# First loads, the change of phase and VectorE's order of passes rearranged in a fused recurrent-attention and FP4 feed-forward kernel

**Trace summary.** The page is one execution under the profiler, slowest core; times in us unless marked ns, Lnnn a source line. Parts: engine busy times, 40 slices in busy tenths (PEclk is TensorE's granted clock), DMA queues, the critical chain, the costliest instruction groups (busy, mean ns, idle before and its releaser), DMA issues.

```text
span 1656.5 us, 26465 instructions; the slowest of 8 cores (1643.8 to 1656.5 us)
## 1 busy us (share of the span) xinstructions
PE 1468.5 (89%) x7488; PEld 692.0 (42%) x7488; DVE 1158.2 (70%) x1852; ACT 733.1 (44%) x1210; POOL 999.5 (60%) x675
## 2 busy tenths in 40 slices
PE   0488888887887749999999999999999999999997
PEld 0133333333333314454445444544444444444443
DVE  1487877787883437777777777777777777777764
ACT  3266556666555414443444344434443444343221
POOL 3366656566665436676667666756775676666443
PEclk9899999999999979999999999999999999999999
DMA  9986686897884494455444544554455445544432
GB/s 173 230 224 187 194 212 177 214 217 182 212 209 96 92 166 102 95 105 120 88 95 107 119 88 95 109 117 89 94 111 115 91 94 110 114 92 91 89 75 53
DMA packets 400369, 217.02 MB, mean 131 GB/s; under 512 B 341344, under 2 KB 375136, under 8 KB 399712
## 3 DMA queue, kind: packets, MB, share of 16 engines
q1 hardware_dynamic: 388736, 198.55, 53.7%
q0 software_dynamic: 2272, 8.39, 3.6%
q10 hardware_dynamic: 9216, 8.39, 1.6%
HBM read 110.15 MB, written 47.97 MB: 95 GB/s over the span
## 4 chain that ended last, share of the span: by engine, by line
PE 62%; DVE 11%; issue 8%; DMA 6%; ACT 5%; POOL 4%; SPq 4%; ACTq 0%; DVEq 0%; POOLq 0%
PE psGU L714 36%; PE psD L690 18%; PE psGU L742 6%; DVE Y L358 4%; POOL O L384 3%; DVE Y L360 3%; DVE bscale L340 2%; SPq L450 2%; ACT expo L957 2%; DMA X<-x 2%; DMA xqf<-O 1%; ACT xqf L904 1%; PE psGU L768 1%; DMA qfm_d<-qst 1%; PE psGU L744 1%
## 5 line engine op out<-in xcount | busy, mean ns | idle before, releaser
L384 POOL TENSOR_TENSOR O<-Y,bscale 128x768 bf16<-128x768 f32 (+1 forms) x196 | 367.9, 1877 | 308.0 <-DVE Y L360 308.0
L376 ACT ACTIVATE psC<-Y 128x512 f32<-128x512 f32 (+1 forms) x392 | 218.5, 574 | 501.6 <-POOL Y L367 325.4
L367 POOL TENSOR_TENSOR Y<-Y,brs 128x1024 f32<-128x1024 f32 (+1 forms) x127 | 237.0, 1866 | 265.7 <-DVE brs L351 262.7
L714 PE MATMUL psGU<-wgT_q,xqf 128*128 128x512 bf16 (+1 forms) x1536 | 338.9, 364 | 28.3 <-DMA xqf<-O 18.7
L714 PE MATMUL psGU<-wuT_q,xqf 128*128 128x512 bf16 (+1 forms) x1536 | 336.1, 362 | 0.0
L690 PE MATMUL psD<-wdT_q,hqfm 128*128 128x512 bf16 x1408 | 326.1, 380 | 1.5 <-DMA hqfm<-O 1.5
L360 DVE SCALAR_TENSOR_TENSOR Y<-psC,Y 128x512 f32<-128x512 f32 (+1 forms) x392 | 260.5, 665 | 41.6 <-DVE Y L358 0.9
L358 DVE SCALAR_TENSOR_TENSOR Y<-psC,Y 128x512 f32<-128x512 f32 (+1 forms) x392 | 257.1, 656 | 43.5 <-ACT psC L376 39.5
L714 PEld LDWEIGHTS psGU<-wgT_q,xqf 128*128 128x128 bf16 x1536 | 149.4, 98 | 184.0 <-issue 32.9
L714 PEld LDWEIGHTS psGU<-wuT_q,xqf 128*128 128x128 bf16 x1536 | 150.6, 98 | 154.9 <-issue 1.7
L690 PEld LDWEIGHTS psD<-wdT_q,hqfm 128*128 128x128 bf16 x1408 | 135.4, 98 | 154.4 <-issue 3.5
(11 more groups left out here) (70 smaller groups left out, 1312.9 us busy)
## 6 DMA issues: line engine op xcount, KB each, us to landing
X<-x SPq DMA_DIRECT2D x63, 512.0 KB, 4.8
out<-X SPq DMA_DIRECT2D x32, 512.0 KB, 2.7
W<-wg SPq DMA_DIRECT2D x22, 512.0 KB, 5.0
W<-wu SPq DMA_DIRECT2D x22, 512.0 KB, 5.8
xhc<-xnfm_d SPq DMA_DIRECT2D x64, 128.5 KB, 2.7
W<-wd SPq DMA_DIRECT2D x16, 512.0 KB, 6.8
qfm_d<-qst ACTq DMA_DIRECT2D x64, 128.0 KB, 3.4
xnfm_d<-xnfm SPq DMA_DIRECT2D x8, 1024.0 KB, 6.3
```

The source lines that it names most:

```text
L367: g.sig(g.e.tensor_tensor(yv(n)[:, 0:width].rearrange("p (b k) -> p b k", k=16), src.rearrange("p (b k) -> p b k", k=16), brs[:, n % 2, 0: ...
L376: a.sig(a.e.activation(c[:, 0:w], yv(n)[:, lo:lo + w], AF.Abs, scale=SHIFT), s_abs)
L384: g.sig(g.e.tensor_tensor(O[:, n % 3, 0:width].rearrange("p (b k) -> p b k", k=16), yv(n)[:, 0:width].rearrange("p (b k) -> p b k", k=16), ...
L714: ins = e.matmul(psGU[:, 2 * pr + k, 0:cw], xqfm[j % 2][:, kc, :], w[:, kc, c0:c0 + cw], start=(kc == 0), stop=(kc == KC - 1))
```

**Old kernel.**

- time, median of 3: 1655.79 us (1655.72 to 1663.39)
- the profiled execution, slowest core: 1658.06 us, its span 1656.5 us
- busy in the span: PE 1468.5, DVE 1158.2, POOL 999.5, ACT 733.1 us

**Reference program.**

```python
xn = layernorm(x)                                   # x: 16 x 2048 x 1024, f32
q = elu(xn @ Wq.T) + 1 ; k = elu(xn @ Wk.T) + 1 ; v = xn @ Wv.T      # 16 heads of 64
kv_state = einsum('bhnd,bhne->bhde', k, v) ; k_state = k.sum(axis=2)
attn_out = einsum('bhnd,bhde->bhne', q, kv_state) / max(q . k_state, 1e-6)
local = 3-tap convolution of xn along the sequence, per channel
s = (attn_out + local) @ Wp.T + bp

def fp4_quant_dequant(t):                           # blocks of 16 on the last axis
    scale = max(max|block| / 6, 1e-12)
    return nearest_of(GRID, |t / scale|) * sign(t) * scale
fp4_linear(a, w) = fp4_quant_dequant(a) @ fp4_quant_dequant(w).T
h = silu(fp4_linear(xn, w_gate)) * fp4_linear(xn, w_up)              # 2816 wide
out = x + s * silu(fp4_linear(h, w_down))
```

**Patch.** Five things. (1) `wq` blocks 2 and 3 are loaded once group 0 has been transposed, not before; `wv` is loaded at units 5 and 6. (2) The first 16 units are the q of groups 0 and 1, and the k and v of both groups follow; the layernorm of groups 1 and 2 is placed anew (`sums_at`, `stats_at`, `norm_at`, `turn_at`). (3) In the quantization jobs of phase 1, VectorE has the maximum between the two grid passes of the first half, and the scale pass and the elu of the next unit between those of the second half; the reciprocal comes after. (4) In the last group the transposed reads of the quantized down weight (`turn_wd`) lie later and the conv stores lie after the loads. (5) At the change of phase three of those reads come ahead of the transposes of the first hidden tile, the others are spread out to the next tile, and the four loads of `wp` are spread too.

```diff
     def unit(u):
         g_, l = u // UPG, u % UPG
-        if g_ in (0, NG - 1):
+        if u < 2 * UPG:
+            if u < 16:
+                return "q", u, 0, u // 8
+            return "kkvv"[u % 4], (u - 16) // 4, u % 2, (u - 16) // 16
+        if g_ == NG - 1:
...
+    sums_at, stats_at, norm_at, turn_at = {}, {}, {}, {}
+    for i in range(4, NT):
+        g_, k = i // 4, i % 4
+        if g_ == 1:
+            u0, at = 0, ((0, 1, 3, 4), (1, 4), (2, 3, 5, 6), (2, 3, 5, 6))
+        elif g_ == 2:
+            u0, at = UPG, ((0, 2, 11, 13), (3, 14), (9, 10, 16, 17), (10, 11, 17, 18))
+        else:
+            u0, at = (g_ - 1) * UPG, ((0, 2, 9, 11), (3, 12), (5, 6, 14, 15), (6, 7, 15, 16))
...
-                    y.wait_ge(s_u, UPG * (g_ - 1))
+                    y.wait_ge(s_u, last_of_group[g_ - 2] + 1)
... sync_prog, last group
-                    if l in (10, 12, 14, 16):
-                        turn_wd(l - 10)
...
-                    if l % 3 == 2:
-                        q = l // 3
-                        store_loc(q)
-                        if q + 2 < CLEAD:
-                            load_xhc(q + 2)
+                    if l % 3 == 2 and l // 3 + 2 < CLEAD:
+                        load_xhc(l // 3 + 2)
+                    if l in (11, 14, 17, 20):
+                        turn_wd((l - 11) // 3 * 2)
+                    if l % 3 == 0 and l:
+                        store_loc(l // 3 - 1)
+            store_loc(CLEAD - 1)
... sync_prog, phase 2
+            for gk in (8, 10, 12):
+                turn_wd(gk)
             for j in range(NT + 1):
                 if j:
                     turn_h(j - 1, 2)
+                if j == 1:
+                    turn_wd(20)
                 if j < NT:
                     load_loc(j)
                     turn_h(j, 0)
-                    if j == 0:
-                        for gk in (8, 10, 12):
-                            turn_wd(gk)
                     if j + 1 < NT:
                         n = job_x(j + 1)
                         y.wait_ge(s_out, n + 1)
                         if j >= 1:
                             y.wait_ge(s_gu, NH * j)
                         y.sig(e.dma_start_transpose(out=xqfm[(j + 1) % 2][:], in_=O[:, n % 3, :]), s_ot[n % 3])
+                    if j == 0:
+                        turn_wd(14)
...
                     turn_h(j, 1)
                     if j == 0:
-                        for gk in range(14, DC, 2):
-                            turn_wd(gk)
+                        turn_wd(16)
...
+                    if j == 0:
+                        turn_wd(18)
... vector_prog
             def first_half(n):
-                if 0 <= n - 2 < NJ1:
-                    job_grid(v, n - 2, 0, width_of(n - 2), psC1)
+                grid1(n - 2, 0, 0)
                 if n < NJ1:
                     w_max(n)
-
-            def second_half(n):
-                if 0 <= n - 2 < NJ1:
-                    job_grid(v, n - 2, 1, width_of(n - 2), psC1)
+                grid1(n - 2, 0, 1)
+
+            def second_half(n, k):
+                grid1(n - 2, 1, k)
                 if n < NJ1:
-                    job_scales(v, n, width_of(n))
+                    if k:
+                        job_recip(v, n, width_of(n))
+                    else:
+                        job_scale(v, n, width_of(n))
...
             for u in range(NU):
-                kind, i, h = unit(u)
+                for n in unit_slots.get(u - 1, []):
+                    second_half(n, 0)
+                kind, i, h, _ = unit(u)
...
                     v.sig(e.scalar_tensor_tensor(dst, expo[:, m % 2, :], 1.0, ubank(u), ALU.min, ALU.max), s_kq)
+                for n in unit_slots.get(u - 1, []):
+                    second_half(n, 1)
                 for n in unit_slots.get(u, []):
                     first_half(n)
-                for n in unit_slots.get(u - 1, []):
-                    second_half(n)
... gpsimd_prog
             load_blocks(wq, wqT_d, 2, 4, s_wq[1])
             stats(1)
+            slot(1)
+
+            for k in range(2):
+                g.wait_ge(s_tx[k], 2)
             for k in (2, 3):
                 load_blocks(wq, wqT_d, 2 * k, 2 * k + 2, s_wq[k])
-            slot(1)
-            g.wait_ge(s_xn, 4)
+            slot(2)
             for k in range(2):
                 load_blocks(wk, wkT_d, k, k + 1, s_wk[k])
-            slot(2)
-            for k in range(2):
-                load_blocks(wv, wvT_d, k, k + 1, s_wv[k])
...
+                if u in (5, 6):
+                    load_blocks(wv, wvT_d, u - 5, u - 4, s_wv[u - 5])
...
-                        for k in range(4):
-                            load_rows(wp, wpT_d, k, s_wp)
+                        load_rows(wp, wpT_d, 0, s_wp)
```

More of the change, by code:

```diff
@@ L141, in unit @@
         g_, l = u // UPG, u % UPG
-        if g_ in (0, NG - 1):
+        if u < 2 * UPG:
[3 more added lines that the diff above has]
+        if g_ == NG - 1:
             if l < 8:
-                return "q", l, 0
-            return "kkvv"[(l - 8) % 4], 4 * g_ + (l - 8) // 4, l % 2
+                return "q", 8 * g_ + l, 0, g_
+            return "kkvv"[(l - 8) % 4], 4 * g_ + (l - 8) // 4, l % 2, g_
         i, r = l // 6, l % 6
-        return ("q", 2 * i + r // 3, 0) if r % 3 == 0 else ("kv"[r % 3 - 1], 4 * g_ + i, r // 3)
+        return ("q", 8 * g_ + 2 * i + r // 3, 0, g_) if r % 3 == 0 else ("kv"[r % 3 - 1], 4 * g_ + i, r // 3, g_)
     kq_before = [0] * (NU + 1)
     v_before = [0] * (NU + 1)
-    last_of = {}
+    first_of_group, last_of_group, last_of = {}, {}, {}
     for u in range(NU):
-        kind, i, h = unit(u)
+        kind, i, h, g_ = unit(u)
         kq_before[u + 1] = kq_before[u] + (kind != "v")
@@ L157, in build_program @@
         last_of[kind, i] = u
-    def states_after(u):
-        return [i for i in range(max(0, 4 * (u // UPG) - 1), 4 * (u // UPG) + 4) if last_of["v", i] + 2 == u]
+        last_of_group[g_] = u
+        first_of_group.setdefault(g_, u)
+    states_after = {last_of["v", i] + 2: i for i in range(NT - 1)}
+    sums_at, stats_at, norm_at, turn_at = {}, {}, {}, {}
[7 more added lines that the diff above has]
+            u0, at = (g_ - 1) * UPG, ((0, 2, 9, 11), (3, 12), (5, 6, 14, 15), (6, 7, 15, 16))
+        sums_at.setdefault(u0 + at[0][k], []).append(i)
+        norm_at.setdefault(u0 + at[2][k], []).append(i)
+        turn_at.setdefault(u0 + at[3][k], []).append(i)
+        if k % 2:
+            stats_at.setdefault(u0 + at[1][k // 2], []).append(i // 2)
     order = []
@@ L229, in build_program @@
         s_sc = sem("s_sc")
+        s_sg = sem("s_sg")
         s_rcp = sem("s_rcp")
@@ L341, in job_max, with job_scale, job_recip @@
                                     apply_absolute_value=True), s_red)
+        def job_scale(v, n, width):
+            nb = width // 16
+            v.wait_ge(s_red, n + 1)
+            v.sig(v.e.tensor_scalar(bs(n, nb), bs(n, nb), 1.0 / 6.0, 1e-12, ALU.mult, ALU.max), s_sg)
+        def job_recip(v, n, width):
+            nb = width // 16
+            v.wait_ge(s_sg, n + 1)
+            if n >= 2:
+                v.wait_ge(s_y, n - 1)
+            v.sig(v.e.reciprocal(brs[:, n % 2, 0:nb], bs(n, nb)), s_rcp)
         def job_scales(v, n, width):
@@ L353, in job_grid, with grid_pass @@
         def job_grid(v, n, h, width, c):
+            grid_pass(v, n, h, width, c, 0)
+            grid_pass(v, n, h, width, c, 1)
+        def grid_pass(v, n, h, width, c, k):
             lo, w = hw_of(width, h)
             y = yv(n)[:, lo:lo + w]
[L357 to L360, removed]
+            if k == 0:
+                v.wait_ge(s_abs, 2 * n + h + 1)
+            else:
+                v.wait_ge(s_t, 2 * n + h + 1)
+            v.sig(v.e.scalar_tensor_tensor(y, c[:, 0:w], GRID, y, ALU.max, ALU.subtract), s_q if k else s_t)
         def job_product(g, n, src, width):
@@ L525, in sync_prog @@
                 g_, l = u // UPG, u % UPG
[L526 to L533, removed]
+                for k in turn_at.get(u, []):
+                    turn_xn(k)
+                    if nload < NT + 2:
+                        load_x(nload)
+                        nload += 1
+                if g_ + 1 < NG and l == 20:
+                    store_xn(g_ + 1)
                 for n in unit_slots.get(u, []):
@@ L648, in tensor_prog @@
             for u in range(NU):
-                g_, l = u // UPG, u % UPG
-                kind, i, h = unit(u)
+                kind, i, h, g_ = unit(u)
                 xg = xnfm[g_ % 2]
@@ L655, in tensor_prog @@
                     t.wait_ge(s_ve, v_before[b + 1])
-                if l == 0:
+                if u == first_of_group[g_]:
                     for k in range(2):
@@ L659, in tensor_prog @@
                 if kind == "q":
-                    if g_ == 0 and l % 2 == 0:
-                        t.wait_ge(s_wq[l // 2], 1)
+                    if g_ == 0 and i % 2 == 0:
+                        t.wait_ge(s_wq[i // 2], 1)
```

(52 more changed lines are left out.)

**Effect.** New time over old: 1.0434, so slower.

The changed kernel is slower: 1730.07 us median (1723.04 to 1740.69) against 1658.49 us, a ratio of 1.0434 with a 95% interval of 1.0367 to 1.0500. In some executions, whatever the kernel, the cores of one die have a lower granted clock and take longer (up to 1896 us); the ratios leave these out. The profiled execution took 1725.84 us, with a span of 1724.3 us on its slowest core against 1656.5 us: 67.8 us more.

The account below looks back on a forecast made before the run. TensorE was taken as almost always busy from 610 us, so gains had to come from the first 96 us, phase 1's rate or the change of phase: 1655.8 - 14 - 17 + 11 = 1636 us, 1615 to 1656 in 8 of 10.

Parts of the forecast that it names:

- The start gains 14 us: First 96 us: with half of wq held back the first matmul starts near 30 us, not 51.9; 14 of 22 us counted.
- The wait for psC1 costs 34 us at most, and 11 once waits for the exponential have absorbed it: Phase 1 jobs: VectorE waits 0.79 us for psC1's refill, net 0.5 us a job, 34 us over 69 jobs; 11 counted lost.
- Three dependent gaps of 0.1 us go from each job: Phase 1, VectorE: each quantization job loses three dependent gaps of about 0.1 us, 0.3 us in all.
- 15 us are gained at the change of phase, and 2 in the last group: Change of phase: three reads earlier, the rest later, against TensorE's 18.7 us stand, 15 us; last group's conv loads, 2 us.
- The strongest way to the other side: Whole kernel: psC1 wait costs its full 34 us, start gives only 7 as wk and wv come late; 1668 us; slower 0.08.

**Why the prediction was wrong.**

The main causes, with their numbers. The changed kernel took 1730.1 us against 1658.5 (ratio 1.0434). Two parts of the change made it slower, one by 2.5% and one by 0.7 to 1.6%. First, VectorE's maximum was moved between the two grid passes of a job's first half. It had covered the time in which ScalarE refills the one-bank buffer psC1 for the second half; now VectorE idles there, 0.80 us in some four jobs of five. Alone in the kernel before, the new order of VectorE made 1705.4 us (ratio 1.025), and moving the maximum back behind the passes, nothing else, took that to 1667.0 us (ratio 1.0015). Second, wv was loaded during the sixth and the seventh unit of matmuls, across the transposes that the ninth unit needs. With the load behind them the changed kernel went from a ratio of 1.0434 to 1.0275. With VectorE's order put back the same repair took it from 1684 us (two executions) to 1672.8 us (ratio 1.0054).

**The start gains 14 us.** This step failed, in sign. The start lost 35.6 us by the 17th unit (from 101.87 to 137.51 us), and 29.2 us still with VectorE's order put back (131.07). The prediction read rightly that a transpose had hung 21.65 us while weights came in, and that the first matmul could come near 30 us (29.70). It named wq as what came in; wq's last loads were in flight for part of that time, and wk for all of it (issued at 25.93 and 26.5 us, landed 19.2 and 23.7 us later). It failed to ask the same of the new transposes: tiles 4 to 7 are now turned at 63 to 87 us, the last of them right behind the second load of wv. That one took 32.8 us beside wv, and 3.5 us with wv held back. The prediction treated the weights' bytes as the price, and took as a sign of it a pause of 7.54 us ahead of the eighth unit, which was a wait for VectorE's elu; the price was that transpose and casting load (f32 in memory, bf16 on the chip, issued by GpSimd) slow each other, down to 102 GB/s for all that was in flight. On this the Trainium skill, "DMA: Bandwidth & Descriptors", section "Queues, rings and completion order", says that each DMA engine takes turns between its queues a packet at a time. The trace agrees in one stretch, with 267 packets of the casting queue against 245 of the other from 26 to 36 us of the kernel before. It does not in others, with 220 against 510 from 36 to 47 us and 200 against 1,864 from 86 to 115 us after the change. There the measurement decides, and taking turns is not shown to explain the hang.

The early first matmul was also worth less than the 22 us by which it moved. VectorE's first elu stands in its list behind the jobs that run ahead of the units, and those waited for W, a block of feed-forward weights. VectorE's timeline after:

```profile
46.17 1.22 DVE L364 TENSOR_REDUCE bscale<-W 128x64 f32<-128x1024 f32 x1 [5.91 <-DMA W<-wd]
...
51.67 0.69 DVE L869 SCALAR_TENSOR_TENSOR qst<-expo,psR 128x512 bf16<-128x512 bf16 x1 [0.94 <-ACT expo L1012]
```

Four units filled the four banks by 40 us, and the fifth started at 52.62, when the first elu had freed a bank: about where the first unit had started before (51.89). With VectorE's order put back and wv held back the ninth unit came at 88.70 us against 82.31 before, so what is left of the new start costs time.

**The wait for psC1 costs 34 us at most, and 11 once waits for the exponential have absorbed it.** The mechanism was right and its size in the trace too: 0.80 us a wait, forecast 0.79. The absorption was the step that failed. The order cost 41 us (1705.4 us alone; 1725.8 to 1684.6 when put back), above even the 34 named as the bound. The 90 us of waits for the exponential were not slack that a wait elsewhere could use up. Between 160 and 500 us 42.8 of their 47.0 us fall where ScalarE is at a layernorm, a few jobs in each group, while a psC1 wait of 0.80 us falls in 36 of 46 jobs; so the old waits stayed, 0.87 us a job against 0.94. And the delay went on down the loop: ScalarE stood at its |y| for 132.8 us between 160 and 500 us instead of 102.6, GpSimd's product came later, and VectorE then waited 12.7 us for it. Neither was in the sum.

**Three dependent gaps of 0.1 us go from each job.** They do, and somewhat more: two dependent passes start 0.79 us apart and two independent operations 0.60. But the kernel with the maximum behind both passes also closes two of the three and took the same time as before (1.0015, interval 0.9983 to 1.0047), so closing them bought nothing that could be measured.

**15 us are gained at the change of phase, and 2 in the last group.** The 18.7 us wait did go, and came back as others: TensorE's pauses between the first gate-and-up matmul and wp were 2.73, 1.13, 3.82 and 18.71 us before and 2.73, 1.81, 3.13, 6.63 and 7.98 us after, 26.4 against 22.3 in all. The program issues the transposes of wd and of the tiles from one list in order; that the second token tile's place in it was paid by the hidden tiles and the wd blocks is read from these waits and wasn't tried by itself. The stretch gained 2.3 us, less than it scatters from kernel to kernel. With only this part in the kernel before, it was worth 0.5% (1657.3 us, ratio 0.9954), some 8 us where 17 were counted.

**The strongest way to the other side: the psC1 wait costs 34 us, the start gives 7, and the time is 1668 us.** It named the psC1 wait rightly (34 us, measured 41), and missed because it let the start still gain 7 us. It also takes off 15 us where the forecast's sum takes off 17, and it lay outside the stated range, whose upper end was 1656.

What stays open: which of the remaining new parts of the start (16 q units first, half of wq held back, the new places of the layernorms) costs the 11.5 us at the 17th unit that are left with both repairs; of these 6.4 are there by the ninth. The trace shows its transpose in line behind the store of a quantized block for 3.3 us, and later a wait of VectorE of 7.87 us for a q store that ran beside wv, but neither was tried by itself. Open too is how a transpose and a casting load come to slow each other.

**What to carry to other kernels.**

An independent operation between two dependent ones is only free if it isn't already hiding something. Here the maximum covered the refill of a one-bank PSUM buffer (0.8 us a job), and moved half a place forward it covered a gap of 0.2 us and bared the other. Before an operation moves, look at what runs on the other engines under it. Do not count an engine's waits as slack for a new wait before you have seen that both fall in the same turn of the loop; here they did not. And when a transfer is moved earlier, price it beside what will be in flight at its new place, not at its old one.

**What the runs showed of the hardware.**

- A DMA transpose of a 128 x 1024 bf16 tile from SBUF took 3.5 us with no casting load in flight and 32.8 us beside one issued by GpSimd; the load slowed too, from 84 to 48 GB/s. Two plain loads that SyncE issued in the same microseconds took 33.6 and 34.0 us.
- On VectorE an independent operation starts 0.08 us before the one ahead of it ends (374.54 + 0.68 us against 375.14), a dependent one 0.10 us after (326.11 + 0.68 us against 326.89 in the kernel before): 0.79 us from start to start and not 0.60.
- From one VectorE pass that frees a PSUM bank, over a ScalarE write of 512 columns (0.60 us), to the next VectorE pass is 0.80 us of idle, 36 times in 46 jobs (the kernel before with VectorE's new order, 160 to 500 us).
